# All low parts of the probabilities on VectorE in a fused non-local block

## The edit

GpSimd no longer makes low parts of probabilities; VectorE makes those of all eight tiles of a block. One semaphore (p_lo_made) counts them in place of two. In the main stage GpSimd keeps only the low parts of theta for blocks 2 to 7.

```diff
-POOL_J = (1, 3, 5, 7)
...
         def wait_p_lo(eng, v, k, j):
-            if j in POOL_J:
-                wait(eng, p_lo_pool, blk(v, k) * NPOOL + (POOL_J.index(j) + 1))
-            else:
-                wait(eng, p_lo_dve, blk(v, k) * NDVE + (j - sum(q < j for q in POOL_J) + 1))
+            wait(eng, p_lo_made, tile(v, k, j) + 1)
...
-                sp.wait_ge(p_lo_pool, (blk(B - 1, n) + 1) * NPOOL)
-                sp.wait_ge(p_lo_dve, (blk(B - 1, n) + 1) * NDVE)
+                sp.wait_ge(p_lo_made, tile(B - 1, n + 1, 0))
...
             def exp_lo(v, k, j):
-                if j in POOL_J:
-                    return
                 wait(dve, p_hi_made, tile(v, k, j) + 1)
                 nc.vector.tensor_tensor(ring_lo[:, slot(j), :], exp_tile(k, j), f32(ring_hi[:, slot(j), :]),
-                                        ALU.subtract).then_inc(p_lo_dve, 1)
+                                        ALU.subtract).then_inc(p_lo_made, 1)
...
-            def main(b=None, v=None):
-                for k in range(K):
-                    for n, j in enumerate(POOL_J):
-                        if v is not None:
-                            wait(pool, p_hi_made, tile(v, k, j) + 1)
-                            nc.gpsimd.tensor_tensor(ring_lo[:, slot(j), :], exp_tile(k, j),
-                                                    f32(ring_hi[:, slot(j), :]),
-                                                    ALU.subtract).then_inc(p_lo_pool, 1)
-                        if b is not None and 1 <= k < K - 1 and n == 0:
-                            kept_theta_lo(b, k + 1)
+            def main(b):
+                for k in range(2, K):
+                    kept_theta_lo(b, k)
```

More of the change, by code:

```diff
@@ L44, in nonlocal_block_kernel @@
     assert IC == P and C == 2 * P and J == K == 8 and N == K * NB
-    NPOOL = len(POOL_J)
-    NDVE = J - NPOOL
     x_v = x.rearrange("b (c p) n -> b p c n", p=P)
@@ L191, in nonlocal_block_kernel @@
         p_hi_made = sem("p_hi_made")
-        p_lo_dve = sem("p_lo_dve")
-        p_lo_pool = sem("p_lo_pool")
+        p_lo_made = sem("p_lo_made")
         y_copied = sem("y_copied")
@@ L1190, in projections @@
                     proj_x_lo(b, k)
-            def main(b=None, v=None):
-                for k in range(K):
-                    for n, j in enumerate(POOL_J):
-                        if v is not None:
-                            wait(pool, p_hi_made, tile(v, k, j) + 1)
-                            nc.gpsimd.tensor_tensor(ring_lo[:, slot(j), :], exp_tile(k, j),
-                                                    f32(ring_hi[:, slot(j), :]),
-                                                    ALU.subtract).then_inc(p_lo_pool, 1)
-                        if b is not None and 1 <= k < K - 1 and n == 0:
-                            kept_theta_lo(b, k + 1)
-            projections(0)
[L1204 to L1209, removed]
+            def main(b):
+                for k in range(2, K):
+                    kept_theta_lo(b, k)
+            projections(0)
+            with pool.Fori(0, B - 1) as b:
+                main(b)
                 projections(b + 1)
-            main(B - 1, B - 2)
-            main(None, B - 1)
+            main(B - 1)
 def kernel(**inputs):
```

## The program it belongs to

```python
g_x = maxpool2(conv1x1(x, g_w, g_b)).reshape(b, inter, -1).transpose(0, 2, 1)
theta_x = conv1x1(x, theta_w, theta_b).reshape(b, inter, -1).transpose(0, 2, 1)
phi_x = maxpool2(conv1x1(x, phi_w, phi_b)).reshape(b, inter, -1)
f = jnp.einsum('bni,bis->bns', theta_x, phi_x)
f_div_C = jax.nn.softmax(f, axis=1)
y = jnp.einsum('bns,bsi->bni', f_div_C, g_x)
y = y.transpose(0, 2, 1).reshape(b, inter, h, w)
wy = conv1x1(y, W_w, W_b)
...  # normalised over images and pixels for each channel
wy = wy * bn_gamma[None, :, None, None] + bn_beta[None, :, None, None]
return wy + x
```

## Where the time went without the edit

| | |
|---|---|
| median time (3 runs) | 2574.47 us (2572.56 to 2575.34) |
| profiled execution: time, span | 2575.16 us, 2573.4 us |
| TensorE busy | 2353.7 us (91%) |
| VectorE busy | 1956.3 us (76%) |
| ScalarE busy | 1739.6 us (68%) |
| GpSimd busy | 1154.8 us (45%) |
| mean granted clock of TensorE | 0.966 |

### Its profile

One profiled execution on the slowest core, in us unless ns is written; L12 is line 12 of the kernel. 1 busy time (PEld: TensorE's weight loads), 2 busy tenths in 40 slices (PEclk: granted clock), 3 DMA queues, 4 the chain that ended last, 5 costly groups with the idle time before them and its releaser, 6 DMA issues.

```text
span 2573.4 us, 40219 instructions
## 1 busy us (share of the span) xinstructions
PE 2353.7 (91%) x10378; PEld 1878.5 (73%) x10378; DVE 1956.3 (76%) x4069; ACT 1739.6 (68%) x2737; POOL 1154.8 (45%) x836
## 2 busy tenths in 40 slices
PE   8999999999999999999999999999999978666565
PEld 7777787878787878787878787878788756544444
DVE  6886878787888887787878787878796966755555
ACT  2767676868686868676767676776767686655554
POOL 3455555555555555555555554555554535000000
PEclk9999999999999999999999999999999989987787
DMA  4212122221212121303031303131312127999999
GB/s 133 94 51 78 66 79 70 68 71 64 84 51 94 44 98 44 104 29 114 33 110 37 110 33 106 41 106 37 104 44 82 50 82 257 329 403 400 400 405 379
DMA packets 168920, 320.64 MB, mean 125 GB/s; under 512 B 13280, under 2 KB 13920, under 8 KB 168800
## 3 DMA queue, kind: packets, MB, share of 16 engines
q1 hardware_dynamic: 115808, 218.80, 24.8%
q10 hardware_dynamic: 52992, 100.68, 10.3%
HBM read 193.60 MB, written 125.83 MB: 124 GB/s over the span
## 4 chain that ended last, share of the span: by engine, by line
POOL 35%; issue 33%; SPq 10%; PE 10%; DVE 2%; DMA 2%; ACT 2%; POOLq 1%; ACTq 0%; DVEq 0%
POOL ring_lo L1197 23%; SPq L409 7%; POOL ring_lo L1179 6%; SPq L407 4%; POOL th_lo L1186 3%; POOL gn_lo L1179 2%; PE ty_ps L451 2%; PE f_ps L451 1%; PE ty_ps L453 1%; PE ty_ps L452 1%; PE f_ps L452 1%; PE f_ps L453 1%; DVE scores L1158 1%; DMA scores<-y_dram 1%; DMA y_dram<-y 1%
## 5 line engine op out<-in xcount | busy, mean ns | idle before, releaser
L1197 POOL TENSOR_TENSOR ring_lo<-scores,ring_hi 128x512 fp32r<-128x512 f32 x512 | 728.3, 1426 | 650.1 <-ACT ring_hi L667 632.8
L667 ACT ACTIVATE ring_hi<-scores 128x512 fp32r<-128x512 f32 x1016 | 604.3, 625 | 241.0 <-PE ty_ps L453 225.9
L934 DVE TENSOR_SCALAR_CACHE_REDUCE scores<-f_ps 128x512 f32<-128x512 f32 x1024 | 676.1, 683 | 92.8 <-PE f_ps L453 81.8
L941 DVE TENSOR_TENSOR ring_lo<-scores,ring_hi 128x512 fp32r<-128x512 f32 x512 | 507.7, 992 | 116.7 <-ACT ring_hi L667 115.0
L652 ACT ACTIVATE scores<-scores,neg_max 128x2048 f32<-128x2048 f32 x256 | 511.7, 2000 | 20.2 <-DVE neg_max L948 11.5
L451 PE MATMUL ty_ps<-ring_hi,gn_lo 128*128 128x512 f32 x1024 | 421.5, 412 | 30.3 <-DVE gn_lo L985 14.0
L451 PE MATMUL f_ps<-th_hi,phi_lo 128*128 128x512 f32 x1024 | 407.9, 398 | 13.3 <-DVE scores L934 13.3
L453 PE MATMUL ty_ps<-ring_hi,gn_hi 128*128 128x512 f32 x1024 | 402.2, 393 | 0.0
L452 PE MATMUL ty_ps<-ring_lo,gn_hi 128*128 128x512 f32 x1024 | 402.1, 393 | 0.0
L452 PE MATMUL f_ps<-th_lo,phi_hi 128*128 128x512 f32 x1024 | 400.8, 391 | 0.0
L453 PE MATMUL f_ps<-th_hi,phi_hi 128*128 128x512 f32 x1024 | 400.0, 391 | 0.0
(11 more groups left out here) (134 smaller groups left out, 3757.7 us busy)
## 6 DMA issues: line engine op xcount, KB each, us to landing
scores<-x_dram SPq DMA_DIRECT2D x126, 512.0 KB, 15.6
out_dram<-scores ACTq DMA_DIRECT2D x126, 512.0 KB, 8.1
x_raw<-x_dram SPq DMA_DIRECT2D x97, 512.0 KB, 3.6
y_dram<-y ACTq DMA_DIRECT2D x128, 256.0 KB, 2.0
scores<-y_dram SPq DMA_DIRECT2D x62, 512.0 KB, 15.9
y_dram<-th SPq DMA_DIRECT2D x96, 256.0 KB, 2.1
th<-y_dram SPq DMA_DIRECT2D x96, 256.0 KB, 2.7
x_raw<-x_dram SPq DMA_DIRECT2D x64, 256.0 KB, 3.0
```

The costliest lines, as they stand in the source:

```text
L667: nc.scalar.activation(ring_hi[:, slot(j), :], exp_tile(k, j), ACT.Identity).then_inc(p_hi_made, 1)
L934: nc.vector.tensor_scalar(exp_tile(k, j), f_ps[:, j % 4, :], 1.0, None, ALU.mult, ALU.max, accum_out=block_max[:, j, k:k + 1]).then_inc(f_ ...
L941: nc.vector.tensor_tensor(ring_lo[:, slot(j), :], exp_tile(k, j), f32(ring_hi[:, slot(j), :]), ALU.subtract).then_inc(p_lo_dve, 1)
L1197: nc.gpsimd.tensor_tensor(ring_lo[:, slot(j), :], exp_tile(k, j), f32(ring_hi[:, slot(j), :]), ALU.subtract).then_inc(p_lo_pool, 1)
```

## On the chip

The kernel now needs 0.71% more time.

| | before | after |
|---|---|---|
| median time | 2573.98 us (2572.56 to 2575.34, 4 runs) | 2593.41 us (2588.34 to 2594.81, 4 runs) |
| span of the profiled execution | 2573.4 us | 2591.2 us |
| VectorE busy | 1956.3 us | 2091.0 us |
| GpSimd busy | 1154.8 us | 433.5 us |

The ratio is 1.0071, with a 95% interval of 1.0056 to 1.0086: the kernel became slower by 0.7%.

What follows compares the result with a forecast made beforehand. The prediction took TensorE to bound the main stage. Gains of 1 to 1.5 us for each of 15 images, about 18 us, and perhaps 2 us in the last image led to 2556 us, range 2534 to 2578.

Steps and rivals of the forecast that it cites:

- a low part would cost VectorE 0.60 us from start to start: Main stage, VectorE: with GpSimd's overlapping subtractions gone, each low part should take about 0.60 us from start to start.
- one collision a block: Main stage: theta's low parts stay on GpSimd and still collide with VectorE once per block; no size was given.
- 8 x (0.60 + 0.61) = 9.7 us: VectorE's estimated work for a block of eight tiles: a low part and a score store for each, 9.7 us.
- 0.6 us for the low part of y: VectorE, each block: about 0.6 us added to the tiles' 9.7 us for the low part of y.
- VectorE fits into some 12 us of TensorE: Main stage: a block lasts about 12 us of TensorE, so VectorE's work fits, with little to spare.
- The expected gain at the start of an image: Start of each main stage: VectorE's work no longer waits behind GpSimd; 1 to 1.5 us for each of 15 images.
- The expected gain in the last image: Last image, without score stores and with GpSimd making half of the low parts: perhaps 2 us gained.
- The rival that was named: In-order VectorE: waiting low parts hold score stores, scaled-g block exceeds 12 us; 1.5 us lost per image, 2595 us; slower 0.14.

## Afterwards

### Why the prediction was wrong

The main cause of the slowdown: in blocks 1 and 3 of each image VectorE's queue became part of a ring that is longer than TensorE's work. The low part of tile 7, which GpSimd used to make on its own, now stands near the end of VectorE's queue, and TensorE waits for it at the end of the block; ScalarE copies the block's y when TensorE is done, makes the high part of the next block's tile 2 only behind that copy, and VectorE cannot go on past tile 1 without it (this last link is read from the trace; no run moved it). TensorE's waits for low parts of probabilities rose from 15.7 to 33.0 us, 23.4 us of them at the end of blocks 1 and 3. Measured from one copy of y to the next, blocks 1, 2 and 3 went from 11.52, 11.95 and 12.20 us to 12.30, 12.33 and 13.22 us. With the low part of tile 7 alone given back to GpSimd the kernel took 2560.55 us, and with that of tile 1 alone, as many low parts, 2592.75 us; the kernel before took 2576.82 us when measured with these two, and 2573.98 us beside the 2593.41 us of the full change.

Point by point:

- The forecast said that a low part would cost VectorE 0.60 us from start to start once GpSimd's were gone. Right: 0.60 us in the trace after (1093.32 to 1093.92), and the mean duration fell from 992 to 740 ns. What stayed is one collision a block with the low part of theta that GpSimd makes (1.37 us for one low part of VectorE), as the forecast also said.
- The forecast added 8 x (0.60 + 0.61) = 9.7 us and 0.6 us for the low part of y, and held that VectorE fits into some 12 us of TensorE. This is the step that failed, in two ways. First, it compared an amount of work with a period, as if VectorE could start its block whenever it liked. In fact it waits 0.92 us in block 1 for the high part of tile 2, which stands behind the copy of y on ScalarE, and all up to the low part of tile 7 must be over before the next copy: 12.30 us of ring though VectorE was busy for only 11.38 us. Second, it left work out: the 10.3 us have no term for the collision that it named (0.69 us), and none for what only some blocks have, 0.41 us of sums in block 1, and in block 3 eight scaled low parts of g of about 0.27 us each, four of them ahead of the low part of tile 7. Blocks 5 to 7, which have neither, stay between 11.87 and 11.96 us; there the forecast's "fits" was right. Block 2 has neither and still grew, by 0.38 us, for a reason that the forecast did not look at: VectorE's program returns there to the head of its loop, and VectorE stood idle for 1.36 us. In the last image but one, without such a return, block 2 took 11.68 us against 11.66 us before.
- The expected gain at the start of an image, 1 to 1.5 us, was mis-sized: projections and block 0 went from 49.46 to 49.21 us, 0.25 us. TensorE was fuller in the first 10 us of the stage (9.84 us against 8.71 us), but then met the end of block 0, where its last matmuls wait for low parts as well (0.25 us). A gain that the forecast did not name came in block 4, 12.31 to 11.89 us, where TensorE no longer waits for a stored score.
- The expected gain in the last image, 2 us, had the right sign and was too small: 3.84 us (85.70 to 81.86 us).
- The rival that was named, in-order VectorE and a block 3 above 12 us, 1.5 us lost in each image and 2595 us in all, met the size (1.64 us for an image, 2593 us) and block 3. Its mechanism was half right: the low part of tile 2 does wait for ScalarE. But it put the harm on score stores held up behind low parts, and TensorE waits 1.0 us for them in all, less than the 14.0 us of before. That its number came out so close is in part luck.

That order and not amount alone decides was also measured without moving any work between engines: with the 0.41 us of sums placed in VectorE's idle time, block 1 fell from 12.30 to 11.90 us; with the low part of y placed behind that of tile 7, blocks 1 and 3 fell to 11.72 and 12.62 us and the kernel took 2581.55 us, although the products of y then waited 10.9 us for it.

### What to carry to other kernels

An engine that works in order fits into a period only if its queue, from the wait that starts it to the result that the others need last, fits: write down the ring of queues with its waits, and where the program returns to the head of a loop, not the busy share. When work moves onto such an engine, ask which piece the consumer takes last in the period and where that piece will stand in the queue. Giving the helper engine that last piece was the best of what was tried: here one low part of eight on GpSimd was faster than four (2560.55 us against 2576.82 us) and than none (2593.41 us).

### What the runs showed of the hardware

A subtraction of two SBUF operands on VectorE is held up by one on GpSimd that began before it. Rows of GpSimd's timeline (after), in blocks 1 and 2:

```profile
1085.08 1.30 POOL L1175 TENSOR_TENSOR th_lo<-th,th_hi 128x512 fp32r<-128x512 f32 x1 [23.55 <-ACT th_hi L679]
1097.38 1.65 POOL L1175 TENSOR_TENSOR th_lo<-th,th_hi 128x512 fp32r<-128x512 f32 x1 [11.01 <-ACT th_hi L679]
```

In block 1 GpSimd ends at 1086.38; VectorE's low part of tile 2, which began at 1085.56, ends at 1086.93, 0.55 us later, and is shown as 1.37 us long instead of 0.68 us. In block 2 VectorE's low part of tile 1 began first, at 1097.18, and took 0.69 us as usual, while GpSimd's, begun at 1097.38, took 1.65 us instead of 1.30 us. Score stores, which read PSUM, had a mean of 683 ns before and 681 ns after, so nothing shows GpSimd holding them up. The Trainium skill, "SBUF — State Buffer", section "Who interferes with whom", says that a VectorE instruction with two SBUF inputs contends with a GpSimd instruction that reads SBUF, while one with at most one SBUF input does not; this case's trace agrees, with 1.37 against 0.68 us for the first and 683 against 681 ns for the second.

VectorE stands idle for 1.36 to 1.61 us where its program returns to the head of its loop (12 returns after the change, 16.9 us in all). The gap is not a fixed one: with only tile 7 on GpSimd it was 0.28 to 0.53 us, and what sets it is not shown. Before, with VectorE less loaded, block 2 was 11.95 us long with such a return; after, 12.33 us.

Also not expected: with only tile 7 on GpSimd the image took 132.35 us against 133.16 us before, although VectorE then makes seven low parts of eight. By blocks, the gain is in the projections with block 0 (49.46 to 48.92 us) and in block 4 (12.31 to 11.91 us); no run of its own shows the cause.
